# Eight value projections moved in front of the first maximum product of a self-attention stage

## The diff under test

In the self stages the projections of value tiles 0 to 7 stand in front of the first maximum item (behind projection unit 8 on TensorE, or 10 with rotary positions), in banks 5 and 6, and VectorE takes them into `va` there, behind its work of unit 8. TensorE waits for the last of them to be taken before the first item. Value tiles 8 to 15 stay behind the projections, with two items behind each; `AHEAD` is 8. The number of items is as before, and the first 8 tiles have none between them.

```diff
+AHEAD = 8
...
+                def value_tile(t, bank):
+                    if t >= 2:
+                        pe.wait_ge(s["vev"], o["vev"] + t - 1)
+                    for k in range(KD):
+                        lhs = ctx_t[:, k, t * L:(t + 1) * L] if a.cross else xn_t[:, k, t * P:(t + 1) * P]
+                        mm = pe.matmul(ps[0:a.krows, bank, 0:D], lhs, wts["v"][:, k, :],
+                                       start=(k == 0), stop=(k == KD - 1))
+                    mm.then_inc(s["vpj"], 1)
+
...
                     if a.rope and u >= 1:
                         rotate(a, s, o, u - 1)
+                    if u == a.early + 2 * a.rope and not a.cross:
+                        for t in range(AHEAD):
+                            value_tile(t, 5 + t % 2)
+                        pe.wait_ge(s["vev"], o["vev"] + AHEAD)
                     if u >= a.early + 2 * a.rope:
                         max_items(done[0] + a.fill)
...
-                for t in range(nv_t):
-                    if t >= 2:
-                        pe.wait_ge(s["vev"], o["vev"] + t - 1)
-                    elif t == 0:
+                for t in range(0 if a.cross else AHEAD, nv_t):
+                    if t in (0, AHEAD):
                         pe.wait_ge(s["pj_act"], o["pj_act"] + len(units(a)))
-                    for k in range(KD):
-                        lhs = ctx_t[:, k, t * L:(t + 1) * L] if a.cross else xn_t[:, k, t * P:(t + 1) * P]
-                        mm = pe.matmul(ps[0:a.krows, t % 2, 0:D], lhs, wts["v"][:, k, :],
-                                       start=(k == 0), stop=(k == KD - 1))
-                    mm.then_inc(s["vpj"], 1)
+                    value_tile(t, t % 2)
                     max_items(done[0] + a.fill)
...
+                def take_values(t, bank):
+                    dve.wait_ge(s["vpj"], o["vpj"] + t + 1)
+                    dst = va[0:a.krows, t, 0:H * VW].rearrange("p (h n) -> p h n", n=VW)[:, :, 0:DH]
+                    src = ps[0:a.krows, bank, 0:D].rearrange("p (h n) -> p h n", n=DH)
+                    if a.bias:
+                        ins = dve.tensor_tensor(dst, src, wts["bv"][0:a.krows, :].rearrange("p (h n) -> p h n", n=DH), ALU.add)
+                    else:
+                        ins = dve.tensor_copy(dst, src)
+                    ins.then_inc(s["vev"], 1)
...
                     else:
                         split(u)
+                    if u == a.early and not a.cross:
+                        for t in range(AHEAD):
+                            take_values(t, 5 + t % 2)
                     if u >= a.early:
                         max_items(done[0] + a.fill)
...
-                for t in range(B if a.cross else NT):
...
+                for t in range(0 if a.cross else AHEAD, B if a.cross else NT):
+                    take_values(t, t % 2)
                     max_items(done[0] + a.fill)
```

## The computation

```python
q, k, v = (proj(W, b) for W, b in ((Wq, bq), (Wk, bk), (Wv, bv)))   # (B, 16, 1024, 16)
...
att = jnp.einsum('bhtd,bhsd->bhts', q, k) / jnp.sqrt(16)
att = jax.nn.softmax(att, axis=-1)
y = jnp.einsum('bhts,bhsd->bhtd', att, v)
...
x = x + _L0_attn_ref(_layernorm(x), ...)
```

## Baseline

| what | value |
|---|---|
| time, median of 3 runs (lowest, highest) | 1887.86 us (1885.28, 1896.14) |
| the profiled execution: its time, its span | 1896.17 us, 1894.0 us |
| TensorE (PE) busy | 1516.7 us, 80% |
| VectorE (DVE) busy | 1180.9 us, 62% |
| ScalarE (ACT) busy | 875.2 us, 46% |
| maximum reductions, L1139 on DVE, 800 | 675.2 us, mean 886 ns |
| maximum products, L574 on PE, 1024 | 316.7 us, mean 496 ns |
| mean granted TensorE clock | 0.886 |

### Its profile

How to read it: one execution, slowest core, us unless ns; L and a number is a source line. 1 busy time by engine, 2 the same in 40 slices (tenths; PEclk the granted TensorE clock), 3 DMA queues, 4 the chain that set the end, 5 groups by cost and what they waited for, 6 DMA issues and landing times.

```text
span 1894.0 us, 23511 instructions
## 1 busy us (share of the span) xinstructions
PE 1516.7 (80%) x8319; PEld 825.8 (44%) x8319; DVE 1180.9 (62%) x2186; ACT 875.2 (46%) x1301; POOL 302.3 (16%) x362
## 2 busy tenths in 40 slices
PE   1799999998736882993779999999876873879898
PEld 1243333333523372882334333333352362767566
DVE  7378888996685461113777899988375483545333
ACT  1315777777422621221312777777732620557222
POOL 3000111100001103004740000001001103633300
PEclk7768999999966975997877999999996985989999
DMA  4740366600017232531380222220049227887200
GB/s 156 173 105 1 79 138 135 132 2 2 1 45 161 37 112 80 167 117 56 87 212 1 35 35 35 35 35 2 1 116 202 37 50 227 259 236 219 64 22 22
DMA packets 126979, 171.89 MB, mean 91 GB/s; under 512 B 22903, under 2 KB 92523, under 8 KB 126736
## 3 DMA queue, kind: packets, MB, share of 16 engines
q1 hardware_dynamic: 111440, 138.60, 30.9%
q0 software_dynamic: 15424, 31.80, 5.3%
HBM read 100.73 MB, written 69.29 MB: 90 GB/s over the span
## 4 chain that ended last, share of the span: by engine, by line
PE 55%; DVE 23%; issue 7%; DMA 7%; ACT 4%; POOL 2%; SPq 2%; POOLq 0%; DVEq 0%; ACTq 0%
PE ps L627 13%; DVE arena L1139 12%; PE ps L574 11%; PE ps L649 4%; PE ps L749 3%; PE ps L760 3%; PE ps L863 3%; PE ps L586 3%; PE ps L840 3%; PE ps L795 2%; ACT arena L969 2%; PE ps L605 2%; PE ps L803 2%; DMA arena<-leaf_in 2%; PE ps L494 1%
## 5 line engine op out<-in xcount | busy, mean ns | idle before, releaser
L1139 DVE TENSOR_REDUCE arena<-ps 128x2 f32<-128x1024 f32 (+2 forms) x800 | 675.2, 886 | 134.3 <-PE ps L574 79.7
L969 ACT ACTIVATE arena<-ps 128x1024 f32<-128x1024 f32 (+1 forms) x576 | 558.8, 1023 | 257.6 <-PE ps L649 255.7
L574 PE MATMUL ps<-k_stack,q_stack 48*128 48x512 f32 x1024 | 316.7, 496 | 64.6 <-DVE arena L1139 39.2
L627 PE MATMUL ps<-arena 128*32 128x512 f32 x2304 | 316.8, 622 | 4.0 <-ACT norm L961 2.5
L574 PEld LDWEIGHTS ps<-k_stack,q_stack 48*128 48x128 f32 x1024 | 129.0, 193 | 364.1 <-DVE arena L1139 309.6
L649 PE MATMUL ps<-q_stack,k_stack 50*128 50x512 f32 x1024 | 254.7, 436 | 5.9 <-ACT arena L969 3.5
L1579 POOL DMA_DIRECT2D q_stack<-arena x128 | 66.0, 522 | 741.1 <-DVEq L1168 717.7
L649 PEld LDWEIGHTS ps<-q_stack,k_stack 50*128 50x128 f32 x1024 | 128.8, 190 | 51.1 <-ACT arena L969 33.6
L494 PE MATMUL ps<-ident,norm 128*128 128x128 f32 x192 | 43.8, 393 | 109.0 <-DVE norm L1079 108.2
L627 PEld LDWEIGHTS ps<-arena 128*32 128x32 f32 x2304 | 46.2, 109 | 93.6 <-issue 69.2
L494 PEld LDWEIGHTS ps<-ident,norm 128*128 128x128 f32 x192 | 34.4, 214 | 116.3 <-issue 108.1
(11 more groups left out here) (223 smaller groups left out, 2015.8 us busy)
## 6 DMA issues: line engine op xcount, KB each, us to landing
arena<-in_moe_w SPq DMA_DIRECT2D x16, 1024.0 KB, 7.9
q_stack<-q_parts SPq DMA_DIRECT2D x192, 64.0 KB, 5.6
k_stack<-k_parts SPq DMA_DIRECT2D x96, 128.0 KB, 6.2
leaf_in<-arena POOLq DMA_DIRECT2D x3, 4096.0 KB, 17.2
arena<-q_parts SPq DMA_DIRECT2D x96, 128.0 KB, 4.8
arena<-leaf_in SPq DMA_DIRECT2D x45, 256.0 KB, 3.7
leaf_out<-arena SPq DMA_DIRECT2D x45, 256.0 KB, 2.8
q_parts<-arena SPq DMA_DIRECT2D x16, 512.0 KB, 9.3
```

Source lines behind the costliest of these rows:

```text
L574: mm = pe.matmul(ps[:, bank + c - first, :], queries(a, gi, j, False, qc * CH + qt * P, P), keys(a, gi, j, False, kc * CH, CH), start=True ...
L627: mm = pe.matmul(ps[32 * j:32 * j + 32, 4, :], va[:, t, h * VW:h * VW + 32], probs[n % 2][:, j, :], start=(kt == 0), stop=(kt == a.ktiles ...
L969: act.activation(probs[n % 2][0:a.krows, 2 * pr:2 * pr + 2, :], ps[0:a.krows, 2 * pr:2 * pr + 2, :], ACT.Exp, scale=scale)\
L1139: dve.tensor_reduce(dst, src, AX.X, ALU.max).then_inc(s["mfree"], 1)
```

## A guess before measuring

TensorE, in program order, idles before the first maximum product, then runs full at half clock; VectorE bounds the second stage's later rounds. Gains 25 - 1.5 - 10 = 13.5 and 18 - 6 - 10 = 2 us give 1872 us, range 1857 to 1888.

## Timing with the edit

The edit cost 3.0% of the run time.

The changed kernel takes 1948.72 us (median of 4 runs, 1933.91 to 1959.34); the kernel before took 1892.0 us beside it. The ratio is 1.0296, with a 95% interval of 1.0244 to 1.0348: about 3% slower, where 1872 us was forecast.

A forecast was written before the change was run, and what follows sets the result against it.

The forecast's parts named there:

- a gain of 15.5 us: Both self-attention stages together: 13.5 us gained in the first and 2 us in the second, giving 1872 us.
- given back, I take 10 us a stage: Softmax loop of each self stage: the 16 maximum products (24 chunks) moved there cost 10 us.
- a middle between 17 us, if VectorE bound the loop, and 6 us, if TensorE did: Softmax loop: 16 products cost 17 us bound by VectorE, 24 chunks some 6 us bound by TensorE; 10 us taken.
- the clock for the value tiles: Idle stretch: eight tiles take 9 us at full clock, 16.6 us at 2.08 us each; about 13 us expected.
- an overrun of 1.5 and 6 us: Before the first maximum product: eight value tiles, about 13 us, outlast TensorE's idle 11.96 and 7.00 us by this.
- the fall of the clock that the prediction feared for them: Idle stretch: TensorE's clock falls while the eight early value tiles run, so they take about 13 us.
- Eight value rounds removed from the part in front of the loop, 25 and 18 us.: Between projections and softmax loop: eight rounds fewer save 25 us in the first stage, 16 to 20, say 18, in the second.
- where the forecast had 3.2: Value rounds before the loop: one tile and three maximum chunks at half clock take about 3.2 us a round.
- The case that the prediction made against itself.: Both self stages: half-clock tiles (overruns 4.6, 9.6 us), 17 us per loop, 16 us saved in second: 1895 us; no own chance.

## Looking back

### Why the prediction was wrong

The forecast was 1872 us, a gain of 15.5 us; measured were 1948.72 us against 1892.0 us. The main cause: the change puts 16 items per self stage (an item is one or two chunks of maximum products on TensorE and their reduction on VectorE) from the value rounds into the softmax loop, where they set the pace, and at that density TensorE's clock falls to half again and again. Each loop became about 41 us longer (332.2 to 372.7 us, 342.9 to 384.2 us). With the same early value tiles, but four items behind each late one instead of two, so that the loops got as many as before, the loops took 333.2 and 337.7 us again.

**The step that failed: "given back, I take 10 us a stage".** This is what the 16 items were to cost in each softmax loop. Measured were 40.5 and 41.3 us. It has two parts.

- *The pace.* The prediction took a middle between 17 us, if VectorE bound the loop, and 6 us, if TensorE did. There is no middle here: in 100 us at the full clock VectorE reduced 95 items in the kernel before and 95 after, while the steps of the loop (two exponentials each) fell from 38 to 36. That is 1.05 us an item, the 17 us for 16. With 8 items more in the loops instead of 16 they were 8.7 and 8.4 us longer than with the old number. VectorE, 90% busy, looked as if it had room; of the 10.6 us that it stood idle before its reductions in those 100 us, 10.5 ended when a maximum product was done, while TensorE's products in turn waited 7.5 us for reductions. That no item fits into this hand-over is read from the equal counts.
- *The clock.* The prediction weighed the clock for the value tiles, not for the loop, which had stood at 1.00 from 200 to 400 us. In the changed kernel the loops have 58 and 66 us at the half clock, where they had 3 and 29. What this costs can be estimated from the pace: 306 reductions fall into each loop at 1.05 us, and some 24.5 us follow the last one, together 347 us; the loops took 26 and 38 us more. With 291 reductions the same sum leaves about 1 and 11 us in the kernel before. So of 40.5 and 41.3 us about 16 and 14 go to the pace and 25 and 27 come with the half clock. When VectorE's loop reductions read only half the columns, with TensorE's instructions unchanged, the first loop stood at 1.00 throughout and took 316.0 us, in a single run: with VectorE's load so reduced, TensorE's clock did not fall there. The changed kernel's trace shows two levels, stretches of 1.00 and 0.50 in one loop. The Trainium skill ("TensorE: Matmul & The Clock Gate", Part 1: The HAM clock gate) says that the clock is gated by how busy TensorE has been lately and has two levels. The traces agree on the levels. On busy time the profile differs, and it decides here: in the kernel before, TensorE was busy without a gap from 108.8 to 153.0 us in the profile and stood at 0.50 all that time. How much half clock a loop meets varies: with the value tiles in their old place and the same 16 items moved, the two loops had 17 and 58 us of it, and why the first had so little stays open.

**The eight value tiles go into TensorE's idle stretch before the first maximum product, with an overrun of 1.5 and 6 us.** (The first is 13 less 11.96 us, so 1.0 and not 1.5.) In the first stage they did not: TensorE ran two tiles and stood for 14.1 us, since VectorE takes the tiles in program order behind its split of unit 8, which waited 14.43 us on ScalarE and a store: tiles that TensorE had finished at 68.8 us were not taken until that split, begun at 81.84 us, had run. The Trainium skill ("TensorE: Matmul & The Clock Gate", Architectural detail) says that VectorE's queue is strictly first in, first out. The trace agrees with that. The first product came 11.1 us later, counted from the first projection, not 1.5; in the second stage it was 1.9 us, not 6. With the taking put ahead of that split all eight ran in 7.07 us, at a granted clock of 1.00; the fall of the clock that the prediction feared for them did not come.

**Eight value rounds removed from the part in front of the loop, 25 and 18 us.** Less the overruns, 23.5 and 12 us were forecast there; 21.9 and 16.5 us were measured. The size was nearly right, by luck: the overruns were missed in both directions, and in the first stage the eight rounds that stayed ran at the full clock, about 2.1 us each where the forecast had 3.2. Nor was the source the idle stretch. With the tiles left where they were and only their 16 items moved to the loop, the front became 24.0 and 12.5 us shorter. So all of that gain in the first stage, and most of it in the second, came from work pushed into the loop, not from idle time filled.

**The case that the prediction made against itself.** It named the price of 17 us a loop, and came to 1895 us; without the falling clock, and with overruns that were too large in one stage and too small in the other, it stayed 54 us short.

What the filled stretch is worth by itself was measured too: with the values taken ahead of the split and the loops given their old number of items, the kernel took 1897.32 us, ratio 1.004 (1.0012 to 1.0068). So even then there is no gain; the front of the first loop is 6.3 us shorter than before the change, the front of the second 2.8 us longer, and the loops are level.

### What to carry to other kernels

Work that is interleaved as filler belongs to the stretch that it leaves: before moving the host of such work, ask where the filler goes and what sets the pace there. Read the price from the counts of two engines over the same 100 us: if one count stays as the load changes, that engine's items are the pace, whatever idle share it shows. A tile moved into an idle stretch needs its consumer free there too, and an engine that works in program order is not free behind a wait.

### What the runs showed of the hardware

TensorE's clock fell although its waits were short. The longest waits of TensorE in the changed kernel's first loop, 132 to 508 us (who waited for whom: us in total, times, longest us; L575 is the maximum product, L1147 its reduction, L558 a transposition of the maxima, L1152 VectorE's step before it):

```profile
PE ps L575 <- DVE arena L1147: 24.9, 41, 0.8
PE ps L558 <- DVE arena L1147: 4.6, 11, 0.5
PE ps L558 <- DVE arena L1152: 1.6, 1, 1.6
...
```

The one of 1.6 us lies at the loop's end; no other is longer than 0.8 us. In the following 5 us of that loop TensorE was 75% busy and the clock fell, at 428.7 us; in the next 5 us TensorE was busy throughout, at 0.50:

```profile
425.00:430.00 5.00, 3.75 (x23) 1.38 (x26) 4.60 (x7) 2.74 (x4) 0.00 (x0) 0.87 0.00 0
```

The half clock did not grow evenly with the load: 8 more items in each loop gave 13 and 16 us of it, where the old number gave 6 and 15 with the same early tiles, and 16 more gave 58 and 66 us, but only 17 us in the first loop when the tiles kept their old place. In the fourteen loops with whole-width reductions, the time beyond 1.05 us an item and the part behind the last reduction came to 0.35 to 0.71 of the time at the half clock.

Eight value tiles back to back, each taken as soon as it was done, cost 7.07 us at the full clock, 0.88 us each, less than the 1.13 us that a single one shows in the timeline.
